# Converting the expert weights to bf16 during attention instead of in the first pass of each expert

## The diff under test

A list of 432 conversion pairs is made: 256 pieces of the w12 weights (128 x 1408 elements) and 176 of the w3 weights (128 x 1024). Each pair is a load of float32 into a bf16 buffer (wtb, two slots), a wait of GpSimd for that load, and a store of the buffer to the scratch, all on GpSimd's queue. One pair is emitted for each of the 24 steps of the projections, 6 after them, 14 at the start of each attention iteration, and what is left at the end of attention. The first passes of the experts then load bf16 from the scratch like the others; their stores are gone. All w12 loads go to SyncE's queue and all w3 loads to GpSimd's, the first two w3 tiles being emitted at the start of the pass, and the others as soon as the tile two before is used. SyncE waits for all pairs before the output projection's loads, and both queues before the first expert.

```diff
+    es_wtb = ExitStack()
+    wtb = es_wtb.enter_context(nc.sbuf_tensor("wtb", [128, 2, 1408], BF16,
+                                              side="right"))
...
+    tc_jobs = []
+    for k in range(64):
+        for j in range(4):
+            tc_jobs.append((w12f[k, :, j * 1408:(j + 1) * 1408],
+                            w12bf[k, :, j * 1408:(j + 1) * 1408], 1408))
+    for k in range(176):
+        tc_jobs.append((w3f[k, :, :], w3bf[k, :, :], 1024))
+    tc_state = {"i": 0}
+
+    def emit_transcode(n):
+        for _ in range(n):
+            i = tc_state["i"]
+            if i >= len(tc_jobs):
+                return
+            tc_state["i"] = i + 1
+            par = i % 2
+            srcf, dstb, width = tc_jobs[i]
+            S.slot_wait("gpsimd", ("wtb_st", par))
+            ml = S.dma("gpsimd", wtb[:, par, 0:width], srcf, f"tl{par}")
+            S.wait("gpsimd", f"tl{par}", ml)
+            ms = S.dma("gpsimd", dstb, wtb[:, par, 0:width], f"tw{par}")
+            S.slot_set(("wtb_st", par), f"tw{par}", ms)
...
         for fp in range(NCT):
+            emit_transcode(1)
...
     down_proj(2, d["wv"], 16)
 
+    emit_transcode(6)
...
         for qS in range(4):
+            emit_transcode(14)
...
+    emit_transcode(len(tc_jobs))
...
+    S.wait("sync", "tw0", S.cnt.get("tw0", 0))
+    S.wait("sync", "tw1", S.cnt.get("tw1", 0))
     for tb in range(NTB):
...
     def w12_load(e, ts, ht):
         buf = ht % 2
-        q = "gpsimd" if ts == 0 else "sync"
...
+        S.slot_wait("sync", ("w12s", buf))
...
-        if ts == 0:
-            m_w12[(e, ts, ht)] = S.dma("gpsimd", dstb, src32, f"sl{buf}")
-            S.wait("sync", f"sl{buf}", m_w12[(e, ts, ht)])
-            m_wb[(e, ht)] = S.dma("sync", srcb, dstb, f"wb{buf}")
-            S.slot_set(("w12wb", buf), f"wb{buf}", m_wb[(e, ht)])
-        else:
-            S.wait("sync", f"wb{buf}", m_wb[(e, ht)])
-            m_w12[(e, ts, ht)] = S.dma("sync", dstb, srcb, f"rl{buf}")
+        m_w12[(e, ts, ht)] = S.dma("sync", dstb, srcb, f"rl{buf}")
 
     def w3_load(e, ts, ht):
...
+        S.slot_wait("gpsimd", ("w3s", buf))
+        m_w3[(e, ts, ht)] = S.dma(
+            "gpsimd", w3s[:, buf, :],
+            d["w3b"][e, ht * 128:(ht + 1) * 128, :], f"u{buf}")
...
+            w3_load(e, ts, 0)
+            w3_load(e, ts, 1)
...
-                w3_load(e, ts, ht)
...
                 S.slot_set(("w3s", buf), "sp", mm)
+                if ht + 2 < NHT:
+                    w3_load(e, ts, ht + 2)
```

More of the change, by code:

```diff
@@ L156, in build @@
                   "sl0", "sl1", "wb0", "wb1", "u0", "u1", "ub0", "ub1",
-                  "rl0", "rl1", "ru0", "ru1", "gr0", "gr1", "yd0", "yd1"):
+                  "rl0", "rl1", "ru0", "ru1", "gr0", "gr1", "yd0", "yd1",
+                  "tl0", "tl1", "tw0", "tw1"):
         sems[sname] = es_all.enter_context(nc.semaphore(sname))
@@ L204, in build @@
     m_tabs = S.cnt["sd"]
+    w12f = d["w12i"].rearrange("e c m h -> (e c) (m h)").rearrange(
+        "(k p) q -> k p q", p=128)
+    w12bf = d["w12b"].rearrange("e c m h -> (e c) (m h)").rearrange(
+        "(k p) q -> k p q", p=128)
+    w3f = d["w3p"].rearrange("e h c -> (e h) c").rearrange(
+        "(k p) q -> k p q", p=128)
+    w3bf = d["w3b"].rearrange("e h c -> (e h) c").rearrange(
+        "(k p) q -> k p q", p=128)
+    tc_jobs = []
[19 more added lines that the diff above has]
+            S.slot_set(("wtb_st", par), f"tw{par}", ms)
     S.dma("gpsimd", A1[:], d["xT"].rearrange("(c p) t -> p c t", p=128), "sg")
@@ L427, in build @@
     es_2.close()
+    es_wtb.close()
     es_qkv.close()
@@ L599, in build @@
     first_ffn_dma = [True]
+    S.wait("sync", "tw0", S.cnt.get("tw0", 0))
+    S.wait("sync", "tw1", S.cnt.get("tw1", 0))
+    S.wait("gpsimd", "tw0", S.cnt.get("tw0", 0))
+    S.wait("gpsimd", "tw1", S.cnt.get("tw1", 0))
+    S.wait("sync", "sp", m_pe_a3)
+    S.wait("gpsimd", "sp", m_pe_a3)
     def w12_load(e, ts, ht):
         buf = ht % 2
-        q = "gpsimd" if ts == 0 else "sync"
[L604 to L610, removed]
+        S.slot_wait("sync", ("w12s", buf))
         srcb = d["w12b"][e, :, 2 * ht:2 * ht + 2, :].rearrange(
@@ L679, in build @@
                 w12_load(e, ts, ht)
-                S.wait("tensor", (f"sl{buf}" if ts == 0 else f"rl{buf}"), m_w12[(e, ts, ht)])
+                S.wait("tensor", f"rl{buf}", m_w12[(e, ts, ht)])
                 if ht == 0:
@@ L722, in build @@
                 buf = ht % 2
-                w3_load(e, ts, ht)
-                S.wait("tensor", (f"u{buf}" if ts == 0 else f"ru{buf}"), m_w3[(e, ts, ht)])
+                if ht >= 2:
+                    pass
+                S.wait("tensor", f"u{buf}", m_w3[(e, ts, ht)])
                 if ht == 0:
```

## What the kernel has to compute

```python
x = layernorm(x + attention(x))     # x: (8, 2048, 1024); 16 heads, rope on half of each head, causal
x = layernorm(x + ffn(x))

def ffn(x):                          # 8 experts, hidden 2730, gates of the top 2, zero elsewhere
    gating = softmax(where(top2_mask, x @ Wg.T, -inf))
    h1 = einsum('bsd,ehd->bseh', x, W1)
    h2 = einsum('bsd,ehd->bseh', x, W2)
    hidden = silu(h1) * h2
    out = einsum('bseh,edh->bsed', hidden, W3)
    return einsum('bsed,bse->bsd', out, gating)
```

## The kernel as it stood

| what | value |
|---|---|
| time, median of 3 | 7891.62 us (7886.86 to 7910.48) |
| the profiled execution's own time | 7921.04 us |
| its span, slowest core | 7919.5 us (cores from 7861.1 us) |
| TensorE busy | 5572.6 us, 70% |
| VectorE / ScalarE / GpSimd busy | 20% / 11% / 4% |
| HBM read / written | 727.91 MB / 146.80 MB |

### Profiler output for the unedited kernel

How to read it: one execution, slowest core, us unless ns; L and a number is a source line. 1 busy time by engine, 2 the same in 40 slices (tenths; PEclk the granted TensorE clock), 3 DMA queues, 4 the chain that set the end, 5 groups by cost and what they waited for, 6 DMA issues and landing times.

```text
span 7919.5 us, 62586 instructions; the slowest of 8 cores (7861.1 to 7919.5 us)
## 1 busy us (share of the span) xinstructions
PE 5572.6 (70%) x20398; PEld 2040.5 (26%) x20398; DVE 1587.3 (20%) x2608; ACT 861.1 (11%) x1427; POOL 319.0 (4%) x478
## 2 busy tenths in 40 slices
PE   5766666666346876787688678768867876876784
PEld 2221111111112332232233223223322322332231
DVE  3542222222431111111111111111111111111114
ACT  0002233333000100000010000001000000100000
POOL 0000000000001001000100100010010001001000
PEclk7665555555768998999899899989989988998997
DMA  3100000000236447445744744574475457447443
GB/s 46 11 8 1 2 2 2 2 2 2 48 67 134 121 116 136 124 121 120 138 120 118 138 120 118 117 145 122 116 137 124 121 123 143 121 116 141 122 121 101
DMA packets 1078308, 729.95 MB, mean 92 GB/s; under 512 B 57312, under 2 KB 958432, under 8 KB 1077744
## 3 DMA queue, kind: packets, MB, share of 16 engines
q1 hardware_dynamic: 838432, 572.61, 24.5%
q0 software_dynamic: 239568, 153.33, 15.4%
HBM read 727.91 MB, written 146.80 MB: 110 GB/s over the span
## 4 chain that ended last, share of the span: by engine, by line
PE 45%; DMA 37%; DVE 8%; issue 7%; ACT 3%; SPq 0%; DVEq 0%; POOL 0%; POOLq 0%; ACTq 0%
PE pf L791 45%; DMA w12s<-w12b 13%; DMA w3s<-w3b 8%; DMA w12s<-w12i 7%; DMA w3s<-w3p 4%; DVE rzs L791 3%; DMA w3b<-w3s 2%; ACT attTA L791 2%; DMA w12b<-w12s 1%; ACT attTB L791 1%; DVE rbuf L791 1%; DVE oac L791 1%; DVE qtmp L791 1%; DVE lnm L791 1%; DVE t2b L791 1%
## 5 line engine op out<-in xcount | busy, mean ns | idle before, releaser
L791 PE MATMUL pf<-uA,w12s 128*128 128x512 bf16 x5632 | 1466.2, 407 | 691.1 <-DMA w12s<-w12i 353.2
L791 PE MATMUL pf<-w3s,hiddenG 128*128 128x512 bf16 x5632 | 1436.6, 407 | 627.6 <-DMA w3s<-w3b 307.3
L791 PE MATMUL pf<-x1te,w12s 128*128 128x512 bf16 x5632 | 1394.8, 392 | 0.0
L791 DVE TENSOR_TENSOR hiddenG<-s1b,pf 128x512 bf16<-128x512 bf16 x704 | 484.2, 688 | 2787.1 <-PE pf L791 2787.1
L791 ACT ACTIVATE s1b<-pf 128x512 bf16<-128x512 f32 x704 | 420.4, 597 | 5040.9 <-PE pf L791 4980.6
L791 PEld LDWEIGHTS pf<-uA,w12s 128*128 128x128 bf16 x5632 | 542.3, 102 | 1549.8 <-issue 1065.0
L791 PEld LDWEIGHTS pf<-w3s,hiddenG 128*128 128x128 bf16 x5632 | 538.8, 102 | 1534.9 <-issue 1082.4
L791 PEld LDWEIGHTS pf<-x1te,w12s 128*128 128x128 bf16 x5632 | 572.3, 102 | 738.2 <-issue 130.3
L791 DVE TENSOR_TENSOR oac<-pf,oac 128x512 f32<-128x512 f32 x256 | 156.0, 682 | 1947.7 <-PE pf L791 1947.7
L791 DVE RECIPROCAL rzs<-pf 1x512 f32<-1x512 f32 x64 | 214.7, 3355 | 903.5 <-PE pf L791 902.5
L791 PE MATMUL pf<-attTA,V 128*65 128x512 bf16 x320 | 194.2, 607 | 180.2 <-ACT attTA L791 179.9
(11 more groups left out here) (91 smaller groups left out, 1467.1 us busy)
## 6 DMA issues: line engine op xcount, KB each, us to landing
w12s<-w12b SPq DMA_DIRECT2D x528, 512.0 KB, 4.0
w3s<-w3b SPq DMA_DIRECT2D x528, 256.0 KB, 2.6
w12s<-w12i POOLq DMA_DIRECT2D x176, 512.0 KB, 6.9
w12b<-w12s SPq DMA_DIRECT2D x176, 512.0 KB, 4.7
w3s<-w3p POOLq DMA_DIRECT2D x176, 256.0 KB, 4.4
w3b<-w3s SPq DMA_DIRECT2D x176, 256.0 KB, 2.9
xres<-x SPq DMA_DIRECT2D x16, 512.0 KB, 3.5
out<-outb SPq DMA_DIRECT2D x16, 512.0 KB, 2.6
```

The source lines that it names most:

```text
L791: inst = getattr(engine, meth)(*a, **k)
```

## A guess before measuring

GpSimd's conversion pairs, strictly one after another, were taken to bound attention: 7892 us plus 1120 us there, less about 680 us in the experts, gives about 8330 us. It predicted 8300 us, 7900 to 8700, with 0.78 for slower.

## Measured

Run time went up by 6.9%.

The changed kernel takes 8440.48 us (median; 8423.88 to 8601.99) against 7905.82 us before in the same comparisons: a ratio of 1.0686, 95% interval 1.0657 to 1.0715, so it is slower by about 540 us. Up to the output projection the profile can be read as it is.

The account below looks back on a forecast made before the run.

Parts of the forecast that it names:

- Attention grows to the length of the pairs: In attention: 408 pairs at 6.2 us take 2530 us; output projection starts near 3110 us, not 1990 us: +1120 us.
- The first passes of the experts become like the others: In the experts: eight first passes of 249 us become like later ones of 147.0 us, giving back 820 us.
- The w3 loads on GpSimd's queue cost time: Experts: w3 reads leave SyncE's queue, two buffers only; a fifth of a microsecond on 704 tiles takes back 140 us.
- The sum: Whole kernel: 7892 + 1120 - 680 = about 8330 us, the 680 us being the experts' gain left after w3.
- The case against it: Pairs flow at 4.9 us, w3 reads keep latency; attention's end moves 590 us, experts give back 820 us: 7660 us.

## Afterwards

### Why the prediction was right

The main cause of the measured 1.0686 is that the conversion was moved into a stretch too short for it when done one piece after another. GpSimd sends a float32 piece, waits for it to land, stores it and only then sends the next: 6.09 us for each such pair of load and store, 2489 us for the 409 of them, while attention without them is over 1470 us after they begin. The load of the output projection's weights starts 1081 us later. With the stores sent two loads later, so that loads overlap, and two buffers more for it, the delay fell from 1081 to 150 us and the time to 7565 us, on a chip where the kernel before takes about 7950 us; with half of the pieces attention took its 1365 us as before the change, and the time was 7466 us.

- **Attention grows to the length of the pairs: right, in mechanism and size.** The prediction built a pair from a landing of 4.9 us, an issue of 0.9 us and 0.4 us of queueing, 6.2 us; measured were 6.09 us. The landings, 5.5 and 4.2 us for the two sizes, give the 4.9 us that were forecast. The rest is 0.53 us from the landing to the store, 0.54 us from there to the next load, and under 0.1 us for the copies of ytmp between the pairs. No row stood behind the 0.4 us, so that this part came out so near is in part luck. +1120 us was forecast, +1081 us came. That the ytmp copies stand behind the pairs was named as the reason why attention cannot end earlier. It is the way, not the cause: with those copies on SyncE's queue attention ended at 1973 us, and TensorE then waited 1080.7 us (23.1 us before the change) for the output projection's weights, which GpSimd loads after the last pair. The time could not be told from that of the changed kernel (ratio 1.0664).
- **The first passes of the experts become like the others: right, a little smaller.** 820 us were forecast, as eight first passes of 249 us that become 147 us long like the others; with the w3 loads on SyncE's queue as before the change, the expert stage was 770 us shorter than before (5536 to 4766 us). The forecast got the 249 us as what is left of an expert when three later passes of 147 us are taken off. In the kernel before, though, the fourth pass of an expert took 157 to 165 us (145 us in the last expert), and the first passes 233 to 242 us. With bf16 reads and w3 on SyncE's queue the first passes took 145 to 151 us, so one gave some 88 us and not 102 us, and the fourth passes, then 146 to 156 us long, gave a little too.
- **The w3 loads on GpSimd's queue cost time: right, but undersized.** A fifth of a microsecond on each of 704 tiles, 140 us, was allowed; putting these loads back on SyncE's queue, and at the tile's own step, took off 0.0294 of 7906 us, about 230 us give or take 50, or a third of a microsecond a tile. With only two buffers a load can start only when the matmuls of the tile two before are done, so TensorE waits for it, once for every two tiles: two tiles take 5.45 us in place of 4.7 us. Landing, which the forecast looked at, is the smaller part: 2.9 us in place of 2.6 us. The larger part lies before it, as a load starts 0.54 us after the matmuls that free its buffer on GpSimd's queue and 0.08 us after them on SyncE's. This is the term that was mis-sized. The Trainium skill's page "DMA: Bandwidth & Descriptors", section "Issuing engine by pattern", gives simple loads to SyncE as the generally faster way; the landings of 2.9 and 2.6 us agree with it.
- **The sum.** 1081 - 770 + 230 = 541 us on 7906 us gives 8447 us; 8440 us were measured. Each of the three terms is known only to some 50 us, as the cores of one execution and the ratios show, so a fit to 7 us is luck. The forecast of 8330 us from its terms was low by the 50 us too many for the first passes and the 90 us too few for the w3 loads, less the 39 us too many for attention; the first and the last of these are no larger than what each term is uncertain by.
- **The case against it,** pairs at 4.9 us and a time of 7660 us, failed: a piece of 352 KB lands in 5.5 us and not like the 256 KB ones in 4.2 us, a load overlaps with no other, and even a pair of the small kind took 5.25 us (median). Its other condition, that w3 reads keep their latency, failed too.

What stays open: why the overlapped pairs stop at about 3.8 us (from 516.96 to 2057.69 us, 405 of them) with the DMA engines at a share of 0.83, and what sets the landing of a converting load; neither was tried. Nor was the way in which a load of GpSimd's queue comes to start later than one of SyncE's.

### What to carry to other kernels

Before work is moved to an idle queue, count it in that queue's own time: pieces times (landing + issue), if the queue waits for each, against the length of the stretch, and look at which later loads stand behind it. A wait right behind the load it waits for turns a transfer into a latency; here, sending the store two loads later, with two buffers more, took the delay from 1081 to 150 us. For overlapping a transfer with compute, the Trainium skill's page "DMA: Bandwidth & Descriptors", section "Rules for kernel authors", has a like rule: issue early, wait late. The fall from 1081 to 150 us agrees with it, between transfers. Where a tile's load can start only when its buffer comes free, each tenth of a microsecond from the freed buffer to the landing is paid again and again, with two buffers once for every two tiles. So look at both, how soon a queue starts a plain load and how soon it lands it: here SyncE's queue was sooner in both.

### What the runs showed of the hardware

- Converting loads in flight together land later, and so do the stores beside them: one at a time, a 352 KB piece landed in 5.5 us and its store in 2.6 us; with up to three loads in flight 6.6 and 7.0 us, and still the rate rose from 103 to 160 GB/s and the DMA engines' share from 0.50 to 0.83.
- The same plain load, 256 KB of bf16, started 0.54 us (median) after the matmuls that free its buffer on GpSimd's queue and 0.08 us on SyncE's, and landed 2.9 and 2.6 us after its start.
- The first passes also held TensorE's clock down. Before the change the granted clock was 0.79 to 0.84 in the eight first passes, between its levels of 1.2 and 2.4 GHz, with TensorE waiting often for loads, and 0.97 to 1.00 in the second and third passes. Where the first passes read bf16 and w3 came by SyncE's queue, it was 0.97 to 0.99 in them. Over the expert stage it rose from 0.92 to 0.98. Busy TensorE time for the same 16974 matmuls fell from 4187 to 3917 us, so some 270 of the 770 us are matmuls that ran faster, and the rest are waits that went away. A row from within a first pass of the kernel before, at 0.78:

```profile
3000.00:3150.00 150.00, 103.35 (x354) 39.86 (x354) 17.02 (x28) 13.14 (x22) 19.09 (x23) 0.78 0.85 147
```
